# Two-layer transformer block on eight cores: later weights loaded earlier, V's round trip issued by GpSimd

## The chip, the cores and the metric

One Trainium2 chip, all 8 cores, one program on each. The time is the device time of the slowest core, in microseconds. Before the change the median of three runs is 376.1 us (375.69, 376.1 and 384.5).

## What is computed

Two layers over an input of 4 sequences of 1024 tokens of 256 features, 16 heads of 16. Layer 0 is a full (not causal) attention beside a soft decision tree; layer 1 is a causal attention beside a mixture of 8 experts with a shared one:

```
xn = _layernorm(x, axis=-1)
x = x + _L0_attn_ref(xn, W_qkv, b_qkv, W_out, b_out) + _L0_ffn_ref(xn, Wq, routers, leaf_keys, leaf_values, Wout_w, Wout_b)
xn = _layernorm(x, axis=-1)
x = x + _L1_attn_ref(xn, ...) + _L1_ffn_ref(xn, ...)

# layer 0: heads attend to heads of the same token
scores = jnp.einsum('bshd,bsgd->bshg', q, k) / np.sqrt(D_K)
attn = jax.nn.softmax(scores, axis=-1)
context = jnp.einsum('bshg,bsgd->bshd', attn, v)
# the tree: leaf probabilities are products of gates sigmoid(q @ routers.T), eight levels deep
ret = leaf_prob @ leaf_values
```

The layer 0 attention runs among the 16 heads of one token, so every token has its own 16x16 matrix of scores.

## The kernel before

Two cores share a sequence. A core takes 1024 tokens as 8 tiles of 128 for layer 0 and owns 4 of them for layer 1. Every engine walks one list, `ORDER`, that is written out by `orders()`: `ALONE` (the first six tiles of layer 0 and part of the seventh), `BESIDE` (the rest of layer 0, the experts and the projections of layer 1), then `LAST` and `END` (the causal attention). An engine skips the events that do not concern it; all waits are semaphores, and an instruction that waits holds everything behind it on its engine or queue.

In layer 0, `slot(i)` works on tile i: `max0(i)` scores tile i on TensorE (L1172) and takes row maxima on VectorE (L832); `neg0(i)` makes the negated maxima; `exp0(i-1)` scores tile i-1 again (L1191, L1192) and takes exponentials on ScalarE (L1004); `ctx0(i-2)` divides the context of tile i-2 (VectorE L842 and L843, ScalarE L1020); `qk0` (L1114, L959, L963) and `split0` project Q and K of a later chunk of two tiles and split them into three bf16 parts on VectorE (L800 to L802); `vg0(i+1)` projects V and the gates of tile i+1 (ScalarE L989 writes V into `Vt`, L991 and L993 the gates); `pv0(i-1)` multiplies by V (L1200) and evacuates (L1009); `tree0(i+1)` grows the tree on GpSimd (L681 to L689, 16 small operations, the last of which raises `leaf_ready`). ScalarE's `vg0(j)` waits for `leaf_ready` of tile j-1, since the gates have one buffer.

Rows have to become columns by way of DRAM, four times a tile. All but one of these transfers are issued by SP in the order of the list:

- `split0` stores the parts of Q and of K of a chunk (L554, two transfers of 384 KB, each 3072 runs of 128 bytes) and `stack0(i)` loads one tile of them (L524, six transfers). `max0` waits for the landing.
- `vg0` stores V of a tile (L587, 128 KB as 2048 runs of 64 bytes) and `vload0` waits for that store and loads it back (L592, 256 KB as 128 runs of 2 KB). `pv0` waits for it. Before the first store of each of the two V buffers in DRAM they are filled with ones (L560).
- `pv0` stores the context (ScalarE's queue, L1013) and `cload0` waits for that store and loads it (L597). `ctx0` waits for it.

Weights: SP's preamble loads those of layer 0 (L534 to L548). `wload0` (L601), behind slot 0, loads the output projection of layer 0 and the weights of layer 1, 1.26 MB; ScalarE rounds them (L982) and VectorE makes the low parts (L733), both in `weights0(3)`, which stands in slot 2 between `neg0(2)` and `exp0(1)`. `wload` (L518, `load_expert`) loads an expert of 768 KB: experts 0 and 1 behind slots 2 and 3. `WH` and `WL` split expert 0 behind slot 3 (ScalarE L1033, GpSimd L704), expert 1 behind slot 4.

GpSimd issues four transfers before the change, in the preamble alone (L639 twice, L640 and L656).

Of the kernel before, what the change touches and what calls it, by code (L numbers as in the profile page):

```python
# [35 lines left out]
H, DK = 16, 16  # L36
# [201 lines left out]
def orders():  # L238
# [7 lines left out]
    for i in range(OWN + 2):  # L246
        alone += slot(i) + ([("wload0", 0, 0)], [], [("wload", 0, 0)], [("wload", 0, 1)], [], [])[i]
        if i >= WW:
            n = i - WW
            alone += [("wload", 0, n + 1)] * (n > 0) + [("WH", 0, n), ("WL", 0, n)]  # L250
# [47 lines left out]
def build(nc, x, rows, w_qkv, b_qkv, w_out, b_out0, wq, routersT, leafT, woutT, wout_b, w_kqv, b_kqv, b_cols, w_o,  # L298
          b_o, router_w, w_gate, w_up, w_down, out):
    ctx = ExitStack()  # L300
    with ctx:
# [8 lines left out]
        rw_s = sb("rw_s", [P, KD, E])  # L310
# [198 lines left out]
        def _(sp):  # L509
# [38 lines left out]
            sp.dma_start(xs[:, OWN:TB, :], xv[:, OWN:TB, :]).then_inc(s["others_loaded"], 16)  # L548

            for kind, g, n in ORDER:  # L550
# [30 lines left out]
                elif kind == "vg0":  # L581
                    sp.wait_ge(s["v0_ready"], n + 1)
                    if n < 2:
                        sp.wait_ge(s[f"ones_stored{n}"], 16)
                    else:
                        sp.wait_ge(v0_loaded[n % 2], 16 * (n // 2))
                    sp.dma_start(scr_v0[n % 2, :, :, :, 0:DK].rearrange("g t c d -> (t c) g d"), Vt[n % 2]).then_inc(v0_stored[n % 2], 16)  # L587
                elif kind == "vload0":
                    sp.wait_ge(v0_stored[n % 2], 16 * (n // 2 + 1))
                    if n >= 2:  # L590
                        sp.wait_ge(s["c0_done"], n - 1)
                    sp.dma_start(V0[n % 2].rearrange("p c d -> p (c d)"), scr_v0[n % 2].rearrange("g t c d -> (g t) (c d)")).then_inc(v0_loaded[n % 2], 16)  # L592
# [6 lines left out]
                elif kind == "wload0":  # L599
                    for dst, src in ((wout_s, w_out), (w1_s, w_kqv), (wo_s, w_o), (rw_s[:, :, :], router_w)):  # L600
                        sp.dma_start(dst, wv(src)).then_inc(s["w_loaded"], 16)  # L601
# [32 lines left out]
        def _(pool):  # L634
            G = nc.gpsimd
# [8 lines left out]
            def power(at, n, count):  # L644

                pool.wait_ge(s["var_ready"], count)
                G.tensor_tensor(rstd[:, at:at + n], var[:, at:at + n], half[:, 0:n], ALU.pow).then_inc(s["rstd_ready"], 1)  # L647
# [47 lines left out]
            for kind, g, n in ORDER:  # L695
                if kind == "stats0":
                    power(OWN, OWN, 3)
                elif kind == "stats1":
                    power(TB + n, 1, 4 + n)
                elif kind == "tree0":  # L700
                    grow_tree(n)
                elif kind == "WL" and n < WW:
# [693 lines left out]
```

## Time and profile before

| | |
|---|---|
| median of three runs | 376.1 us |
| profiled execution, its own time | 374.37 us |
| its span, slowest core (core 5) | 372.6 us |
| cores' spans | 365.3 to 372.6 us |
| TensorE busy | 295.3 us, 79% of the span |
| VectorE / ScalarE / GpSimd busy | 222.2 / 170.8 / 116.8 us |
| DMA moved | 39.09 MB in 81408 packets, 58037 of them under 512 bytes |
| chain that ended last, by engine | PE 51%, DVE 14%, DMA 13%, issue 8%, SP's queue 6% |

Times are microseconds from the start of the span of core 5. The page names engines PE (TensorE), PEld (its weight load), DVE (VectorE), ACT (ScalarE), POOL (GpSimd) and SP; SPq and POOLq are their queues. The DMA share is the mean busy share of the core's 16 DMA engines in a stretch.

### The profile page before, as it was taken

The page shows a single profiled execution, that of the slowest core. Times are in us where ns is not written, and L with a number is a line of the kernel's source. Part 1 is how long each engine was busy: PE and PEld are TensorE (multiplying, and loading weights), DVE is VectorE, ACT ScalarE, POOL GpSimd, SP SyncE. Part 2 cuts the span into 40 slices and gives each one's busy share as a digit, 9 for nine tenths or more (in the row PEclk, how much of TensorE's full clock was granted, in tenths as well). Part 3 has the DMA queues.
Part 4 walks back from the last instruction along what each step waited for, and adds up shares of the span by engine and source line. Part 5 has one row for each costly group of instructions (what it writes and reads, how often), then busy time and mean ns, then how long its engine had stood idle before and what let it go on. Part 6 is the DMA issues. An engine that isn't in the chain of part 4 may idle for free.

```text
span 372.6 us, 6132 instructions; the slowest of 8 cores (365.3 to 372.6 us)
## 1 busy us (share of the span) xinstructions
PE 295.3 (79%) x2228; PEld 223.0 (60%) x2228; DVE 222.2 (60%) x466; ACT 170.8 (46%) x322; POOL 116.8 (31%) x207
## 2 busy tenths in 40 slices
PE   1354690978297639999999999998988889898984
PEld 0353690968296629878887888955654344444353
DVE  4173380677269636475388598489675858676023
ACT  3051162475057415164554466324135647565760
POOL 4043144005433571447166663335350000000000
PEclk9995696698889857899999999999999989999996
DMA  8548898759886999305253436980006700000001
GB/s 154 103 90 179 141 111 192 174 100 117 200 159 143 153 203 213 69 6 141 73 124 114 113 106 193 184 270 30 0 0 125 149 2 4 0 2 0 2 2 56
DMA packets 81408, 39.09 MB, mean 105 GB/s; under 512 B 58037, under 2 KB 76090, under 8 KB 80994
## 3 DMA queue, kind: packets, MB, share of 16 engines
q1 hardware_dynamic: 78850, 34.99, 46.2%
q10 hardware_dynamic: 2304, 3.67, 4.1%
q8 instruction: 18, 0.29, 0.3%
q0 software_dynamic: 224, 0.03, 0.1%
q14 instruction: 12, 0.10, 0.1%
HBM read 29.32 MB, written 9.22 MB: 103 GB/s over the span
## 4 chain that ended last, share of the span: by engine, by line
PE 51%; DVE 14%; DMA 13%; issue 8%; SPq 6%; ACT 6%; POOL 1%; ACTq 1%; POOLq 0%
PE PS L1114 25%; DMA scr_qk<-piece 6%; PE PS L1313 5%; PE PS L1276 4%; PE PS L1300 4%; DVE nmp L903 3%; PE PS L1172 3%; DMA piece<-scr_qk 3%; DVE piece L733 2%; DMA piece<-scr_c 2%; SPq L524 2%; DMA piece<-in_b_o 2%; SPq L543 2%; PE PS L1191 2%; ACT piece L959 1%
## 5 line engine op out<-in xcount | busy, mean ns | idle before, releaser
L1114 PE MATMUL PS<-xb,piece 128*128 128x512 f32 (+1 forms) x336 | 81.0, 389 | 7.8 <-DVE xb L733 7.5
L903 DVE TENSOR_REDUCE nmp<-PS 128x1 f32<-128x512 f32 (+1 forms) x96 | 53.5, 596 | 27.6 <-PE PS L1279 25.1
L1114 PEld LDWEIGHTS PS<-xb,piece 128*128 128x128 f32 x336 | 59.3, 207 | 17.9 <-DVE xb L733 7.9
L1094 ACT ACTIVATE piece<-PS 128x1024 f32<-128x1024 f32 (+3 forms) x64 | 42.5, 706 | 19.6 <-PE PS L1303 11.1
L1114 PE MATMUL PS<-piece,piece 128*128 128x512 f32 (+1 forms) x216 | 44.9, 351 | 0.0
L1172 PE MATMUL PS<-piece,piece 104*128 104x128 bf16 x128 | 16.8, 296 | 31.6 <-DMA piece<-scr_qk 22.0
L832 DVE TENSOR_REDUCE nm<-PS 128x4 f32<-128x512 f32 x32 | 20.0, 684 | 34.6 <-PE PS L1172 34.6
L720 POOL TENSOR_TENSOR piece<-piece,piece 128x512 fp32r<-128x512 f32 x20 | 30.1, 1505 | 32.9 <-ACT piece L1060 32.9
L1114 PEld LDWEIGHTS PS<-piece,piece 128*128 128x128 f32 x216 | 34.3, 191 | 4.8
L1172 PEld LDWEIGHTS PS<-piece,piece 104*128 104x128 bf16 x128 | 14.0, 121 | 33.2 <-issue 24.8
L1276 PE MATMUL PS<-piece,piece 103*128 103x512 bf16 (+1 forms) x96 | 31.7, 356 | 1.7 <-DVE nmp L903 1.5
L1300 PE MATMUL PS<-piece,piece 103*128 103x512 bf16 (+3 forms) x128 | 29.4, 303 | 1.7 <-ACT piece L1066 0.9
L1191 PE MATMUL PS<-piece,piece 104*128 104x128 bf16 x128 | 25.9, 295 | 4.6 <-ACT piece L998 4.6
L716 POOL TENSOR_TENSOR piece<-piece,piece 128x512 f32<-128x512 f32 x16 | 21.2, 1324 | 23.7 <-DVE piece L878 23.7
L733 DVE TENSOR_TENSOR piece<-piece,piece 128x128 fp32r<-128x128 f32 (+3 forms) x26 | 20.4, 810 | 11.1 <-ACT piece L1033 9.5
L1192 PE MATMUL PS<-piece,pick 128*128 128x128 bf16 x128 | 25.7, 269 | 0.0
L1313 PE MATMUL PS<-piece,piece 128*32 128x512 f32 (+3 forms) x256 | 25.1, 452 | 0.3 <-ACT piece L1094 0.3
L1004 ACT ACTIVATE piece<-PS 128x512 f32<-128x512 f32 x32 | 18.4, 599 | 12.7 <-PE PS L1192 12.2
L1276 PEld LDWEIGHTS PS<-piece,piece 103*128 103x128 bf16 x96 | 9.4, 98 | 23.4 <-DVE nmp L903 13.7
L1055 ACT ACTIVATE piece<-PS 128x512 f32<-128x512 f32 x20 | 11.9, 597 | 23.6 <-PE PS L1114 21.7
L647 POOL TENSOR_TENSOR rstd<-var,half 128x1 f32<-128x1 f32 (+2 forms) x11 | 7.1, 645 | 49.6 <-DVE var L743 49.5
L1033 ACT CAST piece<-piece 128x1536 fp32r<-128x1536 f32 x10 | 14.8, 1480 | 13.1 <-DMA piece<-in_w_down 9.7
(150 smaller groups left out, 527.2 us busy)
## 6 DMA issues: line engine op xcount, KB each, us to landing
scr_qk<-piece SPq DMA_DIRECT2D x8, 384.0 KB, 7.0
piece<-scr_qk SPq DMA_DIRECT2D x16, 192.0 KB, 3.9
piece<-in_w_gate SPq DMA_DIRECT2D x10, 256.0 KB, 3.9
piece<-in_w_up SPq DMA_DIRECT2D x10, 256.0 KB, 4.3
piece<-in_w_down SPq DMA_DIRECT2D x10, 256.0 KB, 4.8
piece<-scr_qk SPq DMA_DIRECT2D x16, 128.0 KB, 4.1
piece<-scr_v SPq DMA_DIRECT2D x8, 256.0 KB, 3.9
piece<-scr_cmb ACTq DMA_DIRECT2D x8, 256.0 KB, 3.5
```

Of the source, the lines that this page charges most:

```text
L716: G.tensor_tensor(h, h, cb[r % 2], ALU.mult).then_inc(s["hf_ready"], 1)
L720: G.tensor_tensor(HR[n % NHR][:, 1, :], HS[n % NHS], HR[n % NHR][:, 0, :].bitcast(F32), ALU.subtract).then_inc(s["hlow_ready"], 1)
L733: return V.tensor_tensor(to, whole, high.bitcast(F32), ALU.subtract)
L903: V.tensor_reduce(nmp[:, hh, i, part:part + 1], PS[:, BANK[event], 0:a_width(i, part)], AX.X, ALU.max).then_inc(s["a_maxed"], 1)
L1094: A.activation(PT[n % 2][:, 2 * p:2 * p + 2, 0:w], PS[:, 2 * p:2 * p + 2, 0:w], ACT.Exp, scale=SCALE).then_inc(s["p_ready"], 1)
L1114: last = M.matmul(to, left(a, k), right(z, k), start=start and n == 0, stop=stop and n + 1 == len(passes))
L1172: last = M.matmul(PS[:, BANK[event], c * P:(c + 1) * P], quad_columns(QS0, ROWS_0, n, c), quad_columns(KS0, ROWS_0, n, c), start=True, sto ...
L1191: M.matmul(to, quad_columns(KS0, ROWS_0, n, c), quad_columns(QS0, ROWS_0, n, c), start=True, stop=False)
L1192: last = M.matmul(to, pick[:, Q4 * c + b:Q4 * c + b + 1].to_broadcast([P, P]), nrT[j % 2], start=False, stop=True)
L1276: last = M.matmul(PS[:, BANK[event], 0:w], QS[g][0:ROWS_1, hh, i * P:(i + 1) * P], KS[g][0:ROWS_1, hh, part * C:part * C + w], start=True, ...
L1300: last = M.matmul(PS[:, hh, 0:C - q0], KS[g][0:ROWS_1, hh, n * P:(n + 1) * P], QS[g][0:ROWS_1, hh, q0:C], start=True, stop=not own)
L1313: last = M.matmul(PS[32 * hh:32 * hh + 32, CTX_BANK, q0:C], vaug[:, n, g * G4 + hh, :], PT[n % 2][:, hh, 0:C - q0], start=n == 0, stop=n = ...
```

## The change

Four weight transfers move from behind slot 0 into SP's preamble. The loads of experts 0 and 1 move from behind slots 2 and 3 to behind slots 0 and 1. The store and the load of V are taken from SP's part of the program and put into GpSimd's, the store ahead of the tile's tree and the load behind it, with the same waits. No computation changes, and the programs of TensorE, VectorE and ScalarE hold the same instructions in the same order.

```diff
-        alone += slot(i) + ([("wload0", 0, 0)], [], [("wload", 0, 0)], [("wload", 0, 1)], [], [])[i]
+        alone += slot(i) + ([("wload", 0, 0)], [("wload", 0, 1)], [], [], [], [])[i]
@@ SP, preamble
             sp.dma_start(xs[:, OWN:TB, :], xv[:, OWN:TB, :]).then_inc(s["others_loaded"], 16)
+            for dst, src in ((wout_s, w_out), (w1_s, w_kqv), (wo_s, w_o), (rw_s[:, :, :], router_w)):
+                sp.dma_start(dst, wv(src)).then_inc(s["w_loaded"], 16)
@@ SP, the loop over ORDER
-                elif kind == "vg0":
-                    sp.wait_ge(s["v0_ready"], n + 1)
-                    if n < 2:
-                        sp.wait_ge(s[f"ones_stored{n}"], 16)
-                    else:
-                        sp.wait_ge(v0_loaded[n % 2], 16 * (n // 2))
-                    sp.dma_start(scr_v0[n % 2, :, :, :, 0:DK].rearrange("g t c d -> (t c) g d"), Vt[n % 2]).then_inc(v0_stored[n % 2], 16)
-                elif kind == "vload0":
-                    sp.wait_ge(v0_stored[n % 2], 16 * (n // 2 + 1))
-                    if n >= 2:
-                        sp.wait_ge(s["c0_done"], n - 1)
-                    sp.dma_start(V0[n % 2].rearrange("p c d -> p (c d)"), scr_v0[n % 2].rearrange("g t c d -> (g t) (c d)")).then_inc(v0_loaded[n % 2], 16)
-                elif kind == "wload0":
-                    for dst, src in ((wout_s, w_out), (w1_s, w_kqv), (wo_s, w_o), (rw_s[:, :, :], router_w)):
-                        sp.dma_start(dst, wv(src)).then_inc(s["w_loaded"], 16)
@@ GpSimd, the loop over ORDER
+                elif kind == "vg0":
+                    pool.wait_ge(s["v0_ready"], n + 1)
+                    if n < 2:
+                        pool.wait_ge(s[f"ones_stored{n}"], 16)
+                    else:
+                        pool.wait_ge(v0_loaded[n % 2], 16 * (n // 2))
+                    G.dma_start(scr_v0[n % 2, :, :, :, 0:DK].rearrange("g t c d -> (t c) g d"), Vt[n % 2]).then_inc(v0_stored[n % 2], 16)
                 elif kind == "tree0":
                     grow_tree(n)
+                elif kind == "vload0":
+                    pool.wait_ge(v0_stored[n % 2], 16 * (n // 2 + 1))
+                    if n >= 2:
+                        pool.wait_ge(s["c0_done"], n - 1)
+                    G.dma_start(V0[n % 2].rearrange("p c d -> p (c d)"), scr_v0[n % 2].rearrange("g t c d -> (g t) (c d)")).then_inc(v0_loaded[n % 2], 16)
```

SP's queue at the end of the preamble, before (`xs` is the input, `scr_own` constant rows, `scr_qk` the parts of Q and K, the last row the first store of ones):

```order
L547 DMA piece_53<-scr_own 8x64x32
L548 DMA xs<-in_x 128x4x256
L554 DMA scr_qk<-piece_57 128x24x64
L554 DMA scr_qk<-piece_58 128x24x64
L560 DMA scr_v<-piece_59 128x512
```

and now:

```order
L547 DMA piece_53<-scr_own 8x64x32
L548 DMA xs<-in_x 128x4x256
L550 DMA piece_110<-in_w_out 128x2x256
L550 DMA piece_117<-in_w_kqv 128x2x768
L550 DMA piece_111<-in_w_o 128x2x256
L550 DMA rw_s<-in_router_w 128x2x8
L556 DMA scr_qk<-piece_57 128x24x64
L556 DMA scr_qk<-piece_58 128x24x64
```

The four weight transfers stand between the last input and the first store of Q and K.

SP's queue from the last load of tile 2's stack to the first load of tile 3's, before:

```order
L524 DMA piece_121<-scr_qk 16x4x512
L601 DMA piece_110<-in_w_out 128x2x256
L601 DMA piece_117<-in_w_kqv 128x2x768
L601 DMA piece_111<-in_w_o 128x2x256
L601 DMA rw_s<-in_router_w 128x2x8
L587 DMA scr_v<-piece_63 128x16x16
L597 DMA piece_70<-scr_c 128x12x32
L592 DMA piece_59<-scr_v 128x512
L524 DMA piece_120<-scr_qk 48x4x512
```

and now (`piece_97` takes expert 0):

```order
L524 DMA piece_121<-scr_qk 16x4x512
L518 DMA piece_97<-in_w_gate 128x2x256
L518 DMA piece_97<-in_w_up 128x2x256
L518 DMA piece_97<-in_w_down 128x2x256
L587 DMA piece_70<-scr_c 128x12x32
L524 DMA piece_120<-scr_qk 48x4x512
```

Ahead of the load of the context stand an expert's three loads instead of four weights and V's store; V's load is gone from behind it.

GpSimd at the end of tile 0's tree, before:

```order
L688 TENSOR_TENSOR piece_81<-piece_80,piece_73 128x128
L689 TENSOR_TENSOR piece_81<-piece_80,piece_81 128x128
L647 TENSOR_TENSOR rstd<-var,half 128x4
L681 TENSOR_TENSOR piece_74<-one,piece_73 128x1
L682 TENSOR_TENSOR piece_74<-one,piece_73 128x1
```

and now:

```order
L675 TENSOR_TENSOR piece_81<-piece_80,piece_73 128x128
L676 TENSOR_TENSOR piece_81<-piece_80,piece_81 128x128
L700 DMA piece_59<-scr_v 128x512
L634 TENSOR_TENSOR rstd<-var,half 128x4
L693 DMA scr_v<-piece_64 128x16x16
L668 TENSOR_TENSOR piece_74<-one,piece_73 128x1
L669 TENSOR_TENSOR piece_74<-one,piece_73 128x1
```

Tile 0's load of V stands between the tree and the next power, and tile 1's store of V ahead of tile 1's tree.

## Rows read from the trace of the kernel before

**Rows 1.** Windows: start:end, length, each engine's busy time, PEclk, DMA share, GB/s
```profile
19.00:26.00 7.00, 5.21 (x25) 4.45 (x23) 5.25 (x8) 5.31 (x13) 3.07 (x7) 1.00 0.29 75
62.00:66.00 4.00, 0.00 (x0) 0.03 (x1) 0.00 (x0) 0.00 (x0) 0.00 (x0) 0.50 0.91 222
137.00:160.00 23.00, 22.74 (x189) 20.60 (x190) 12.84 (x30) 7.15 (x17) 10.08 (x21) 0.78 0.60 125
160.00:245.00 85.00, 84.07 (x504) 69.14 (x503) 58.69 (x106) 43.92 (x78) 42.22 (x32) 1.00 0.49 124
```

**Rows 2.** Chain that ended last, in order of time: start, length, what
```profile
13.04 6.62 DMA piece<-in_b_o
...
27.13 6.21 DMA scr_qk<-piece
...
86.82 7.90 DMA scr_qk<-piece
...
99.82 7.09 DMA piece<-scr_c
...
120.41 9.05 DMA scr_qk<-piece
```

**Rows 3.** SP's queue, timeline: start, length of issuing, line, transfer, count
```profile
16.13 2.90 SPq L548 DMA_DIRECT2D xs<-in_x  x1
25.34 3.28 SPq L554 DMA_DIRECT2D scr_qk<-piece  x2
...
49.07 4.33 SPq L554 DMA_DIRECT2D scr_qk<-piece  x2
...
99.31 0.41 SPq L587 DMA_DIRECT2D scr_v<-piece  x1
```

**Rows 4.** DMA issues by transfer: count, KB each, median us to landing
```profile
piece<-in_w_kqv SPq DMA_DIRECT2D x1, 768.0 KB, 5.8
...
xs<-in_x SPq DMA_DIRECT2D x1, 512.0 KB, 11.3
```

**Rows 5.** VectorE, timeline, with the idle time before and what ended it
```profile
71.24 0.69 DVE L733 TENSOR_TENSOR piece<-piece,piece 128x512 fp32r<-128x512 f32 x1 [1.21 <-ACT piece L982]
72.62 1.76 DVE L733 TENSOR_TENSOR w_r<-piece,w_r 128x1536 fp32r<-128x1536 f32 x1 [0.68 <-ACT w_r L982]
...
74.98 0.94 DVE L842 RECIPROCAL piece<-piece 128x128 f32<-128x128 f32 x1
...
89.76 0.42 DVE L843 TENSOR_TENSOR piece<-piece 128x256 f32<-128x256 f32 x1
...
106.94 0.95 DVE L842 RECIPROCAL piece<-piece 128x128 f32<-128x128 f32 x1 [1.56 <-DMA piece<-scr_c]
107.92 1.74 DVE L843 TENSOR_TENSOR piece<-piece 128x256 f32<-128x256 f32 x1
```

**Rows 6.** ScalarE, timeline: V's evacuations, the weights' rounding, the projection of Q
```profile
55.11 0.37 ACT L989 COPY piece<-PS 128x256 f32<-128x256 f32 x1 [1.64 <-POOL piece L689]
...
70.58 0.62 ACT L982 CAST piece<-piece 128x512 fp32r<-128x512 f32 x1 [10.56 <-DMA rw_s<-in_router_w]
...
90.89 0.38 ACT L989 COPY piece<-PS 128x256 f32<-128x256 f32 x1
...
110.37 1.15 ACT L959 ACTIVATE piece<-PS,bcols 128x128 f32<-128x128 f32 x4
```

**Rows 7.** TensorE, timeline: the projection of Q and K in slot 4
```profile
106.49 3.11 PE L1114 MATMUL PS<-xb,piece 128*128 128x256 f32 x24
```

**Rows 8.** GpSimd, timeline: tile 1's tree, first and last of 16, and an expert's split
```profile
49.44 0.24 POOL L681 TENSOR_TENSOR piece<-one,piece 128x1 f32<-128x1 f32 x1 [10.52 <-ACT piece L993]
...
54.54 0.46 POOL L689 TENSOR_TENSOR piece<-piece,piece 128x128 f32<-128x128 f32 x1
...
105.88 3.50 POOL L704 TENSOR_TENSOR piece<-piece,piece 128x1536 fp32r<-128x1536 f32 x1 [5.02 <-ACT piece L1033]
```

**Rows 9.** One line: GpSimd's transfers of 64 runs, ns min/median/max of issuing
```profile
L639 POOL DMA_DIRECT2D scr_own<-in_rows x2: 532/638/745, 1.3 to 2.0; - x2
```

## The prediction

> **What bounds the kernel now.** I read the windows first. From 137 us on TensorE is all but full: 22.74 of 23 us busy, then 84.07 of 85 [rows 1]. Nothing in the change touches work from there on except that it starts earlier or later, so the change is worth what it moves in the first 137 us, and that shift goes through to the end whole. In those 137 us I read the chain of waits: it runs through round trips by way of DRAM. The store of the parts of Q and K takes 6.21, 7.90 and 9.05 us of it in three of its four turns, and a load of the context 7.09 us once [rows 2]. Between them stand short pieces of VectorE and ScalarE. So four places matter: the start of the first store (25.34) and of the second (49.07) [rows 3], slot 2, where the weights are rounded and split, and slot 4, where VectorE waits for the context. SP's queue, ScalarE's and VectorE's timelines give these places their prices. GpSimd is busy 117 of 373 us, so it looks free; whether it is, is asked below.
>
> **The change part by part.** The terms are made against the profiled execution, 374.37 us with a span of 372.6; its median stands at 376.1, 1.7 above, and I add the sum to both.
>
> *Weights in the preamble.* Four transfers, 256 + 768 + 256 + 8 KB or 1.32 MB, join SP's queue right behind the last input, whose issuing ends at 19.03, and ahead of the first store of Q and K, issued at 25.34 [rows 3]. SP waits for that moment anyway, so there are 6.3 us for the issuing of four, which hide it. The data may not be: a queue's transfers land in order here, as the bias row of 1 KB that took 6.62 us behind the larger ones shows [rows 2]. At 222 GB/s, the rate of the window in which these weights move now, 1.32 MB are 5.9 us; that is the upper end, and the 768 KB alone land after 5.8 [rows 1, 4]. For the lower end: the DMA engines are busy 0.29 of 19 to 26 us [rows 1], which leaves 5.0 us; the weights need 5.9 at share 0.91, or 5.4; so 0.4 us would be left over. But the free time is not freely usable: in that same stretch 512 KB of input needed 11.3 us to land [rows 4], from 16.13 to about 27.4. I take **+3.0**, the middle, with 0.4 to 5.9.
>
> *V's store off SP, ahead of the second store of Q and K.* The parts wait for nothing else there; an issue like the one at 99.31 takes 0.41, with its gap 0.45 [rows 3]: **-0.45**. V's loads, which SP issues behind the pair of stores, blocked nothing: SP waits for those stores anyway.
>
> *Weights gone from slots 0 to 2.* ScalarE waits 10.56 us for the last of them (until 70.58) [rows 6]. Most of this is no gain: `exp0(1)` behind it waits for scores that TensorE makes only after tile 2's stack has landed. VectorE's low parts stand behind `neg0(2)`, which ends 1.21 us ahead of 71.24 either way, and their own work stays. With the rounding done early only the idle time ahead of two of them goes, 1.21 + 0.68 [rows 5], so `ctx0` (74.98) starts 1.9 earlier: **-1.9**. For this its load of the context must land by 73.1 (74.98 - 1.89). It stood behind 1.32 MB and V's store; it now stands behind 768 KB, 3.5 us at 222 GB/s instead of 5.9, and is issued some 1.5 us sooner. The cover is enough.
>
> *Experts loaded in slots 0 and 1.* In slot 4 VectorE waits 1.56 us for the context, whose transfer was behind an expert and V's store; that wait goes. GpSimd's split of expert 0 (L704, 105.88, 3.50 us [rows 8]) moves to about 101, because ScalarE no longer waits for the expert; VectorE's L843, which took 1.74 us beside it and 0.42 without it [rows 5], gets back 1.3. Together 2.9, but the next link, ScalarE's L959 at 110.37, also needs the first half of TensorE's 24 matmuls, 106.49 + 3.11/2 = 108.05 [rows 6, 7]: **-2.3**. What is late next is TensorE itself. The expert's bytes are late for nobody at their new places.
>
> *V's traffic meets Q's and K's.* SP's queue kept V's store behind the pair of stores; GpSimd's does not. V of tile 2 is ready at 55.5, tile 4's at 91.3 [rows 6], tile 6's in like manner near 128, each inside a flight of a pair (issued at 49.07 and some 9 us on its way like the others; 86.8 to 94.7; 120.4 to 129.5 [rows 2, 3]). V's store has 2048 runs against the pair's 6144, one third of 7.9 us or 2.6 if it is served wholly in front. It can at most take what is left of the flight and its own length: 2.6 + 2.6 + 1.5 = 6.7 in all; nothing if the engines had room. Queues share, and V's store has a late start; I take 0.7 each, rounded to **+2.0**, with 0 to 6.7. The loads of V, 128 long runs, fall into it too and are inside these bounds.
>
> *GpSimd's time.* Let g be what a store of V costs GpSimd. Its nearest row has 64 runs and takes 0.53 to 0.75 us [rows 9]; if that were all fixed cost, g is 0.53; if it were all per run, 0.532/64 x 2048 = 17 us. The store of tile 1 stands ahead of a tree of 5.6 us (49.44 to 55.00) [rows 8], for which ScalarE's next V waits already, 1.64 us [rows 6]. V is ready 0.8 us before the gates, so g up to 0.8 costs nothing and more delays ScalarE by g - 0.8, which the slack of the context's load in slot 2 (it lands some 3 us before 73.1) still hides up to g = 4. I take g near the fixed end, under 4: **0**. GpSimd also waits for the store's landing ahead of the load, but the tree lies in between and covers 5 us.
>
> A rule of the Trainium skill (SBUF — State Buffer, "Who interferes with whom") speaks against this move: GpSimd and VectorE share a pair of SBUF ports, and descriptors of GpSimd's transfers are written through it, so one engine holds the other off. Here L843's 0.42 against 1.74 us beside L704 shows such a hold for an arithmetic operation; no row shows it for a transfer. By that rule the sum would grow by up to g at the second split of Q and K, near 49 us.
>
> **Sum:** 3.0 - 0.45 - 1.9 - 2.3 + 2.0 = +0.35 us. 374.4 becomes 374.7, the median 376.1 becomes 376.5.
>
> **The rivals.**
> *A, the forecast:* gains in slots 2 and 4 are paid back in the preamble and in the stores: 376.5, own range 371 to 381. Chance 0.55.
> *B, the weights and V's traffic find room:* 0.4 - 0.45 - 1.9 - 2.3 = -4.2, or 371.9. For it: share 0.29 around 19 to 26. Against it: the 11.3 us of the input in the same stretch. Chance 0.17; 2% needs another 3.3 us, say 0.08.
> *C, on the other side, GpSimd becomes the bound:* per tile it would do store g, tree 5.6, expert's split 3.5, power 0.55, V's load about 0.6, in all 10.2 + g. The pitch of a slot is (120.41 - 86.82)/2 = 16.8 us [rows 2]. So it decides from g = 6.6. At g = 10 each of slots 4 to 7 is 3.4 us longer, 14 in all: 390. For it: 2048 runs are 32 times the largest count that a row shows. Against: those rows look like a fixed cost, the same from first to last. Chance 0.2.
> *D, the two DMA terms at their upper ends:* 5.9 + 6.7 - 4.65 = +8.0, or 384. Chance 0.08.
>
> **How the numbers follow.** About 2%, or 7.5 us, is what a measurement of this kernel tells from no change. Faster: B's tail, 0.08. Slower: most of C (0.15) and half of D (0.04), 0.19. Same: 0.73. The range of 370 to 388 leaves out B's tail below and the larger half of C above, under 0.2 together. The predicted time is A's.
>
> **What would show each step.** The first store of Q and K: the chain's `scr_qk` piece that begins at 27.13 would land near 36 instead of 33.3; if it lands by 34, the preamble term is wrong. Slot 2: L982 runs near 60 us without a wait for `in_router_w`, and L842 starts about 1.9 us nearer to `neg0(2)`'s last operation. Slot 4: no wait of L842 for `scr_c`, L843 under 0.6 us, L704 ahead of both. V's traffic: second to fourth store of Q and K on the chain longer than 9.7, 7.9 and 9.05 us. GpSimd: its V stores under 4 us each, and ScalarE's L989 not idle for L676, the tree's last line then; idle times of many microseconds there are rival C. I would be wrong by most if g is large, or if the weights pass the waiting input in the preamble.

## The result and the profile after

| | before | changed |
|---|---|---|
| median | 375.89 us | 380.07 us |
| all runs | 373.38 to 384.5 us, 4 runs | 378.8 to 381.49 us, 4 runs |
| profiled execution: its own time, span | 374.37, 372.6 us | 379.23, 377.5 us (core 1) |
| mean of the eight cores' spans in it | 370.3 us | 373.9 us |

The ratio is 1.0148, 95% interval [1.0094, 1.0201]: 1.5% slower, 5.6 us. The kernel is slower beyond noise, and the upper end of the interval touches the 2% that I called no change. The median is inside the range, 3.6 us above the number. The chip has a faster and a slower state: each ratio compares runs in the faster one, while medians take in every run, so the two can differ.

The page of the changed kernel, its head, one group of instructions (busy time, mean ns of one, idle time ahead) and DMA queues (packets, MB, share):

```profile
span 377.5 us, 6131 instructions; the slowest of 8 cores (370.1 to 377.5 us)
...
L693 POOL DMA_DIRECT2D scr_v<-piece x8 | 9.7, 1210 | 47.5 <-ACT piece L988 32.3
...
q1 hardware_dynamic: 61186, 31.84, 39.0%
q0 software_dynamic: 1248, 3.18, 4.4%
```

A store of V costs GpSimd 1.21 us, not 10: g is small, rival C is out. Lines moved: L693 is GpSimd's store of V, L700 its load, L556 was L554, and most lines of VectorE, ScalarE and TensorE are one lower.

Its chain of waits in order of time (start, length, what), against [rows 2]:

```profile
8.17 8.42 DMA piece<-in_b_o
...
25.25 13.96 DMA scr_qk<-piece
...
92.22 7.79 DMA scr_qk<-piece
...
103.28 4.00 DMA piece<-scr_qk
...
124.98 7.55 DMA scr_qk<-piece
...
135.70 7.21 DMA piece<-scr_qk
```

The first store of Q and K lands at 39.21 instead of 33.34. The later two, which V's store was to stretch, are no longer than before (7.79 and 7.55 against 7.90 and 9.05). The load of tile 6's stack behind the last of them is: 7.21 us, where the chain before has

```profile
131.88 5.25 DMA piece<-scr_qk
```

SP's queue in the preamble (start, length of issuing, line, transfer), against [rows 3], and the windows around it, against [rows 1]:

```profile
8.61 5.91 SPq L547 DMA_DIRECT2D piece<-scr_own  x2
14.56 2.19 SPq L548 DMA_DIRECT2D xs<-in_x  x1
16.80 4.74 SPq L550 DMA_DIRECT2D piece<-in_w_out  x1
21.58 0.46 SPq L550 DMA_DIRECT2D piece<-in_w_kqv  x1
...
23.82 10.56 SPq L556 DMA_DIRECT2D scr_qk<-piece  x2
```

```profile
14.00:19.00 5.00, 4.00 (x18) 4.00 (x19) 2.79 (x8) 1.94 (x5) 0.00 (x0) 1.00 0.44 126
19.00:26.00 7.00, 4.79 (x23) 4.03 (x22) 5.56 (x9) 3.57 (x9) 4.90 (x12) 1.00 0.54 94
```

The two broadcasts of constant rows (L547, 32 KB each in runs of 64 bytes, 8 partitions) take 5.91 us to issue on this core (1.9 to 5.9 over the eight, 3.6 in the mean), the first weight behind the input 4.74, and the 1.32 MB do not fill the free time: the share is 0.54 at 94 GB/s (0.50 in the mean of the cores, 0.28 to 0.75).

VectorE at the end of the weights' split in slot 2 and in slot 4 (start, length, idle time in brackets), against [rows 5]:

```profile
76.52 0.69 DVE L732 TENSOR_TENSOR piece<-piece,piece 128x512 fp32r<-128x512 f32 x1
77.12 1.76 DVE L732 TENSOR_TENSOR w_r<-piece,w_r 128x1536 fp32r<-128x1536 f32 x1
...
111.68 0.94 DVE L841 RECIPROCAL piece<-piece 128x128 f32<-128x128 f32 x1
112.66 0.42 DVE L842 TENSOR_TENSOR piece<-piece 128x256 f32<-128x256 f32 x1
```

All three idle times (1.21, 0.68 and 1.56 us) are gone, and L842 takes 0.42 instead of 1.74. Those gains came.

VectorE shows an effect that the sum did not have. The split of tile 6's chunk, and GpSimd at the same time:

```profile
117.01 0.43 DVE L800 CAST piece<-piece 128x512 bf16<-128x512 f32 x1
...
118.08 0.69 DVE L799 TENSOR_TENSOR piece<-piece,piece 128x512 f32<-128x512 f32 x1
118.80 1.15 DVE L800 CAST piece<-piece 128x512 bf16<-128x512 f32 x1
119.98 0.69 DVE L801 TENSOR_TENSOR piece<-piece,piece 128x512 bf16<-128x512 f32 x1
```

```profile
118.51 1.21 POOL L693 DMA_DIRECT2D scr_v<-piece  x1 [7.63 <-ACT piece L988]
```

The second of two equal casts takes 1.15 instead of 0.43 us: it lies beside GpSimd's issuing of V's store. The subtraction at 118.08, for over half of its time beside the same issuing, keeps its 0.69.

This hold is real, but it isn't what delays the store of these parts. They are ready at 119.98 + 0.69 = 120.67, and the fourth store is issued at 124.21. In both kernels the third and the fourth store of Q and K stand on SP's queue behind the load of the context, which waits for ScalarE's store of the context to land. The chain goes that way. Before the third store (before, core 5):

```profile
82.91 0.44 ACTq L1013
83.38 0.46 ACTq L1013
83.86 1.74 DMA scr_c<-piece
...
86.05 0.72 SPq L554
```

and now (core 1):

```profile
87.58 0.44 ACTq L1012
88.05 1.17 ACTq L1012
89.25 1.77 DMA scr_c<-piece
...
91.46 0.72 SPq L556
```

The four issues of the context's store took together, on ScalarE's queue, before and now:

```profile
82.58 1.72 ACTq L1013 DMA_DIRECT2D scr_c<-piece  x4
```

```profile
87.26 2.44 ACTq L1012 DMA_DIRECT2D scr_c<-piece  x4
```

In all 14 kernels of this document and on all eight cores the parts are ready at least 3.1 us before their third and their fourth store is issued.

Where the time went, segment by segment along the path. Each number is the mean over the eight cores, worked out from the timelines of the profiled executions:

| segment | before | changed | difference | the prediction |
|---|---|---|---|---|
| start to issue of the first Q/K store | 23.95 | 25.51 | +1.56 | } +3.0 |
| its flight, to issue of tile 0's stack | 9.36 | 12.19 | +2.83 | } |
| to tile 0's maxima | 7.22 | 7.60 | +0.38 | 0 |
| to the second store | 8.35 | 7.63 | -0.72 | -0.45 |
| its flight | 9.02 | 8.97 | -0.05 | +0.7 |
| tile 2's stack to its maxima | 7.39 | 8.91 | +1.52 | 0 |
| to ScalarE's projection of Q (slot 2) | 10.48 | 8.35 | -2.13 | -1.9 |
| that to the third store | 8.87 | 9.72 | +0.85 | 0 |
| its flight | 8.09 | 8.06 | -0.03 | +0.7 |
| tile 4's stack to the projection in slot 4 | 16.75 | 14.50 | -2.25 | -2.3 |
| that to the fourth store | 9.15 | 9.71 | +0.56 | 0 |
| its flight | 8.67 | 8.06 | -0.61 | +0.7 |
| tile 6's stack to V of tile 7 | 15.88 | 17.42 | +1.54 | 0 |
| sum | | | +3.45 | +0.35 (the three 0.7 rounded to 2.0) |

The rows are from one execution of each kernel. Behind them next to nothing changes: the mean span is 3.6 us longer. The slowest cores of the two executions lie 4.9 us apart, the medians 4.2.

### The profile page after: what moved, and what is told of

Same layout as the page of the kernel before. It is cut to its first block, busy times and chain, and to the rows that moved or that the text cites. A ratio compares the mean times of both kernels' runs of the same rounds, so it can differ in the third digit from the quotient of the medians.

```text
span 377.5 us, 6131 instructions; the slowest of 8 cores (370.1 to 377.5 us)
## 1 busy us (share of the span) xinstructions
PE 293.5 (78%) x2228; PEld 221.7 (59%) x2228; DVE 222.8 (59%) x466; ACT 171.4 (45%) x322; POOL 132.0 (35%) x223
## 2 busy tenths in 40 slices
DMA packets 64767, 39.08 MB, mean 104 GB/s; under 512 B 41653, under 2 KB 59706, under 8 KB 64354
## 3 DMA queue, kind: packets, MB, share of 16 engines
q0 software_dynamic: 1248, 3.18, 4.4%
## 4 chain that ended last, share of the span: by engine, by line
PE 48%; DMA 21%; DVE 11%; ACT 7%; issue 5%; SPq 5%; ACTq 2%; POOL 2%
PE PS L1113 24%; DMA scr_qk<-piece 8%; PE PS L1312 5%; DMA piece<-scr_qk 4%; PE PS L1275 4%; PE PS L1299 4%; DMA piece<-scr_c 3%; DMA scr_c<-piece 3%; DVE nmp L902 3%; DMA piece<-in_b_o 2%; PE PS L1171 2%; ACT piece L958 2%; SPq L524 2%; DVE piece L732 2%; ACTq L1012 2%
## 5 line engine op out<-in xcount | busy, mean ns | idle before, releaser
L1113 PE MATMUL PS<-piece,piece 128*128 128x512 f32 (+1 forms) x216 | 45.7, 356 | 0.0
L1171 PE MATMUL PS<-piece,piece 104*128 104x128 bf16 x128 | 16.8, 297 | 36.5 <-DMA piece<-scr_qk 27.4
L1113 PEld LDWEIGHTS PS<-piece,piece 128*128 128x128 f32 x216 | 35.2, 197 | 4.7
L1171 PEld LDWEIGHTS PS<-piece,piece 104*128 104x128 bf16 x128 | 14.1, 121 | 38.0 <-issue 25.0
L732 DVE TENSOR_TENSOR piece<-piece,piece 128x128 fp32r<-128x128 f32 (+3 forms) x26 | 23.0, 908 | 10.0 <-ACT piece L1032 9.4
L693 POOL DMA_DIRECT2D scr_v<-piece x8 | 9.7, 1210 | 47.5 <-ACT piece L988 32.3
L1190 PEld LDWEIGHTS PS<-piece,piece 104*128 104x128 bf16 x128 | 15.8, 123 | 5.1 <-issue 5.0
```

Of the source, the lines that this page charges most:

```text
L732: return V.tensor_tensor(to, whole, high.bitcast(F32), ALU.subtract)
L1113: last = M.matmul(to, left(a, k), right(z, k), start=start and n == 0, stop=stop and n + 1 == len(passes))
L1171: last = M.matmul(PS[:, BANK[event], c * P:(c + 1) * P], quad_columns(QS0, ROWS_0, n, c), quad_columns(KS0, ROWS_0, n, c), start=True, sto ...
L1190: M.matmul(to, quad_columns(KS0, ROWS_0, n, c), quad_columns(QS0, ROWS_0, n, c), start=True, stop=False)
```

## The experiments

Each ratio is to the kernel before, run on the same chip beside it, with its 95% interval.

**e1_weights_preamble.** The kernel before with the four weights in the preamble, nothing else.

```diff
-        alone += slot(i) + ([("wload0", 0, 0)], [], [("wload", 0, 0)], [("wload", 0, 1)], [], [])[i]
+        alone += slot(i) + ([], [], [("wload", 0, 0)], [("wload", 0, 1)], [], [])[i]
@@ SP, preamble, behind xs
+            for dst, src in ((wout_s, w_out), (w1_s, w_kqv), (wo_s, w_o), (rw_s[:, :, :], router_w)):
+                sp.dma_start(dst, wv(src)).then_inc(s["w_loaded"], 16)
```

> Only the four weight transfers move into the preamble; the experts stay behind slots 2 and 3, V stays on SP. Theory 1 (the preamble's bytes stand ahead of the first store of Q and K): the first max0 starts 4 to 5 us later than before, as in the changed kernel; of this slot 2 gives back about 2 (1.9 on VectorE), so the time is 2 to 3 us above the kernel before. Theory 2 (the changed kernel lost its time to V's traffic on GpSimd's queue, and the late first store is only its symptom): first max0 within 1 us of before, time 2 us below before.

Measured: 378.01 us, 1.0080 [1.0049, 1.0111], +3.0 us. Tile 0's maxima start 5.4 us late, slot 2 gives back 2.2 (10.48 to 8.32). So this part alone loses, where I had +3.0 - 1.9 = +1.1.

**e2_experts_early.** The kernel before with the experts behind slots 0 and 1, the weights where they were.

```diff
-        alone += slot(i) + ([("wload0", 0, 0)], [], [("wload", 0, 0)], [("wload", 0, 1)], [], [])[i]
+        alone += slot(i) + ([("wload0", 0, 0), ("wload", 0, 0)], [("wload", 0, 1)], [], [], [], [])[i]
```

> Only the loads of experts 0 and 1 move, to behind slots 0 and 1; the four weights stay behind slot 0, ahead of expert 0. Theory 1: slot 4 gains 2.3 us (no wait of L842 for the context, L843 not beside GpSimd's split), but tile 0's context load now stands behind 768 KB more, 3.5 us at 222 GB/s, and lands some 1.8 us after the weights' low parts are done: net -0.5 us, within 1 us of the kernel before. Theory 2 (the expert's place does not matter): no change, and slot 4 as before.

Measured: 374.85 us, 0.9994 [0.9966, 1.0022]. Slot 4 gains: from tile 4's first score to the projection 7.2 us instead of 9.4. But in slot 2 the context's load now stands behind weights and an expert (VectorE, timeline):

```profile
75.51 0.95 DVE L842 RECIPROCAL piece<-piece 128x128 f32<-128x128 f32 x1 [1.72 <-DMA piece<-scr_c]
```

A wait for the context of 1.72 us has come up there, where before there was none; slot 2 (10.48) becomes 11.78. The experts' gain needs the weights gone from slot 0. The third store of Q and K loses another 1.2 us here: ScalarE's context store, with the second expert's loads issued some 5 us ahead of it, lands later (2.34 us from the end of its issuing to SP's next issue, against 1.29 before, means of the cores).

**e3_v_on_gpsimd.** The kernel before with V's store and load on GpSimd, as in the diff of the change.

```diff
@@ SP, the loop over ORDER
-                elif kind == "vg0":
-                elif kind == "vload0":
@@ GpSimd, the loop over ORDER
+                elif kind == "vg0":
+                elif kind == "vload0":
```

> Only V's store and load move to GpSimd's queue. Theory 1: issuing of a store is 1.2 us and hidden; SP gains 0.45 us ahead of the second store of Q and K, and V's traffic falls into flights of Q and K's stores and stack loads and costs 1 to 3 us: time 0.5 to 2.5 us above before. Theory 2 (V on GpSimd is where all of the change's loss comes from): 4 us above before.

Measured: 378.97 us, 1.0095 [1.0066, 1.0124], +3.6 us, where I had -0.45 + 2.0 = +1.55.

**e4_weights_between.** The changed kernel, its weights issued behind the stacks of tiles 0 and 1, near 43 us.

```diff
+    alone += [...] + [("stack0", 0, j) for j in first] + [("wload0", 0, 0)]
@@ SP, preamble
-            for dst, src in ((wout_s, w_out), (w1_s, w_kqv), (wo_s, w_o), (rw_s[:, :, :], router_w)):
-                sp.dma_start(dst, wv(src)).then_inc(s["w_loaded"], 16)
```

> The changed kernel with one thing else: the four weight transfers are issued behind the loads of tiles 0 and 1's stacks (near 43 us) instead of in the preamble. There SP waits 5 us for the next parts, and the DMA engines were 0.4 busy in the kernel before. Theory 1: the first max0 is back at the time of before (4 to 5 us earlier than in the changed kernel), the slot 2 and slot 4 gains stay, so 3 to 5 us faster than the changed kernel and 0 to 1 us below the kernel before, if the weights are gone before the second store of Q and K. Theory 2 (V's traffic is the cause): as slow as the changed kernel.

Measured: 374.94 us, 1.0000 [0.9975, 1.0025]. Tile 0's maxima start 1.0 us late instead of 4.8, slot 2 keeps its gain (8.44), and V's cost on GpSimd eats it: tile 2's stack to its maxima 9.04.

The parts add up within their intervals of about 1 us each: 3.0 + 0.0 + 3.6 = 6.6 us against 5.6 measured for all (2 us either way). Two terms are larger than I had them. The next two kernels take up the first.

**e5_broadcasts_last.** e1 with one more edit: the two broadcasts of constant rows go behind the input and the weights.

```diff
+            sp.dma_start(xs[:, OWN:TB, :], xv[:, OWN:TB, :]).then_inc(s["others_loaded"], 16)
+            for dst, src in ((wout_s, w_out), (w1_s, w_kqv), (wo_s, w_o), (rw_s[:, :, :], router_w)):
+                sp.dma_start(dst, wv(src)).then_inc(s["w_loaded"], 16)
             for stack_, src in ((QS0, rows_q0), (KS0, rows_k0)):
                 to = stack_[0][ROWS:ROWS_0, 0, :, :, :].rearrange("p c h t -> p (c h) t")
                 sp.dma_start(to, src.unsqueeze(1).to_broadcast([TG, Q4 * H, UT])).then_inc(s["own_loaded"], 16)
-            sp.dma_start(xs[:, OWN:TB, :], xv[:, OWN:TB, :]).then_inc(s["others_loaded"], 16)
```

> e1's kernel (weights in the preamble, nothing else) with one thing else: SP's two broadcasts of constant rows (L547, 8 partitions, 64 runs of 64 bytes each) are issued behind the last input and the weights instead of ahead of them. Theory 1 (the broadcasts' short runs on few DMA engines hold up what stands behind them, and so the free DMA time from 19 to 26 us could not be used): the weights land earlier and the first max0 is no more than 2 us later than before, against 5.4 in e1; time 2 to 4 us below e1. Theory 2 (the preamble is short of bandwidth, whatever the order): the first max0 is 5 us late as in e1, time as e1.

Measured: 372.35 us, 0.9952 [0.9926, 0.9978]. Against e1 the same bytes cost 1.3% less. SP's queue and the windows of this kernel:

```profile
11.96 0.40 SPq L545 DMA_DIRECT2D xs<-in_x  x1
12.40 1.44 SPq L547 DMA_DIRECT2D piece<-in_w_out  x1
13.88 1.35 SPq L547 DMA_DIRECT2D piece<-in_w_kqv  x1
...
16.86 4.38 SPq L550 DMA_DIRECT2D piece<-scr_own  x2
```

```profile
14.00:19.00 5.00, 2.22 (x10) 2.22 (x11) 2.38 (x9) 0.73 (x2) 0.00 (x0) 1.00 0.86 249
19.00:26.00 7.00, 6.48 (x32) 5.71 (x30) 5.76 (x8) 4.81 (x13) 4.08 (x9) 1.00 0.76 230
```

Input and weights are issued by 16.8 instead of 23.8 and move at 249 and 230 GB/s, where the changed kernel has 126 and 94. Tile 0's maxima start 0.5 us later than before, not 5. Over the eight cores the last weight is issued by 17.1 us here and by 25.5 in the changed kernel, and the DMA share from 14 to 19 us is 0.87 against 0.41. The broadcasts themselves take as long to issue in either place (means of 3.8 and 3.6 us). Two things aren't taken apart: the broadcasts have short runs and also go onto only 8 partitions, and no kernel moves them without the weights, so part of the gain of this kernel over the one before can be the input's, which is issued earlier too.

**e6_broadcasts_last_experts.** e5 with the experts behind slots 0 and 1; V stays on SP.

```diff
-        alone += slot(i) + ([], [], [("wload", 0, 0)], [("wload", 0, 1)], [], [])[i]
+        alone += slot(i) + ([("wload", 0, 0)], [("wload", 0, 1)], [], [], [], [])[i]
```

> e5's kernel with the experts' loads behind slots 0 and 1, as in the changed kernel; V stays on SP. If theory 1 of e5 holds: e5 minus the 2 us that slot 4 gives back in e2, that is 2 to 4 us below the kernel before. If theory 2 holds: 1 us above the kernel before.

Measured: 371.81 us, 0.9919 [0.9884, 0.9954], 3.0 us less than before and the fastest of those that move the whole of V. With the broadcasts out of the way the weights' move gains (e5). The experts' move adds 1.2 us more, which the intervals of e5 and e6 don't separate from nothing; slot 4 does gain its 2 us in the timelines (16.04 to 13.93).

**e7_v_store_on_gpsimd** and **e8_v_load_on_gpsimd.** The kernel before with one half of V's round trip on GpSimd, the other on SP.

```diff
@@ e7: SP to GpSimd
+                elif kind == "vg0":      # GpSimd: the waits and the store of V
@@ e8: SP to GpSimd
+                elif kind == "vload0":   # GpSimd: the waits and the load of V
```

> Only V's store moves to GpSimd's queue, its load stays on SP at its old place. Theory 1 (the store, which now falls into the flights of Q and K's parts, costs the time): 2 to 4 us above before, as e3 (3.6). Theory 2 (the load costs it): within 1 us of before.

> Only V's load moves to GpSimd's queue, its store stays on SP. Theory 1 (the store costs the time): within 1 us of before. Theory 2 (the load costs it): 2 to 4 us above before, as e3.

Measured: store 377.53 us, 1.0068 [1.0036, 1.0099]; load 376.11 us, 1.0069 [1.0039, 1.0099]. Each half costs about as much (together 1.4%, more than the 0.95% of both in e3, so they don't simply add), and not by the same road. VectorE's second split cast before the fourth store and GpSimd's rows, of e7:

```profile
114.52 1.17 DVE L801 CAST piece<-piece 128x512 bf16<-128x512 f32 x1
```

```profile
114.23 1.23 POOL L699 DMA_DIRECT2D scr_v<-piece  x1 [5.04 <-ACT piece L989]
```

and of e8, the same cast, then VectorE's L752 beside an expert's split:

```profile
115.11 0.43 DVE L801 CAST piece<-piece 128x512 bf16<-128x512 f32 x1
...
141.21 2.68 DVE L752 TENSOR_SCALAR piece<-xs,mv,rstd 128x256 f32<-128x256 f32 x1
```

```profile
139.60 0.62 POOL L701 DMA_DIRECT2D piece<-scr_v  x1 [1.39 <-DMA scr_v<-piece]
140.25 3.47 POOL L704 TENSOR_TENSOR piece<-piece,piece 128x1536 fp32r<-128x1536 f32 x1
```

With the store on GpSimd the cast is held (1.17 for 0.43 us), but the parts again wait 3.4 us or more for their turn. What is late on the path is ScalarE's store of the context: its issuing is 2.31 us in slot 2 and 1.91 in slot 4, where it is 1.64 with V's store on SP (means of the cores). Also the loads of tile 2's and tile 6's stacks reach their maxima 0.8 and 1.3 us later. With the load on GpSimd the cast and the context's store are as before, but GpSimd first waits 1.39 us for V's store, then issues 0.62, and the 3.5 us of L704 begin that much later, on top of L752, which takes 2.68 for 0.40. In the timelines of all cores the VectorE time lost beside L704 is 5.6 us a core before, 5.7 in e7 and 7.0 in e8; of this L752 has 0.4, 0.2 and 2.5. In e8 tile 6's maxima start with their stack as before (+0.2) and V of tile 7 follows 1.4 us late; in e7 it is the other way round (+1.3 and +0.1).

**e9_after_broadcasts_last.** The changed kernel with the edit of e5.

> The changed kernel, with one edit: SyncE's two broadcasts of constant rows are issued behind the last of the inputs and the weights that the preamble loads. Theory 1 (two causes that add: the broadcasts ahead of the added weights, and V on GpSimd's queue, some 3.6 us): the first piece's softmax starts within 1.5 us of the kernel before, the time falls 4 to 6 us against the changed kernel's 380.1, to 373 to 376. Theory 2 (the weights' bytes themselves cost the preamble's time): the first softmax starts over 3 us late, as in the changed kernel, and the time stays at 378 to 381.

Measured: 374.94 us, 1.0047 [1.0013, 1.0080], 1.0% or 3.8 us below the changed kernel's ratio. Tile 0's maxima start 0.5 us late. The first theory of the two holds; the gain is just short of its 4 to 6 us.

**e10_after_v_on_sync.** The changed kernel with V back on SP.

> The changed kernel with V's stores and loads back on SyncE's queue: weights in the preamble and experts early alone. Theory 1 (V's cost adds to the preamble's): 3 to 4 us below the changed kernel, 376 to 377.5, that is 1 to 3 us above the kernel before. Theory 2 (the late preamble covers V's cost): within 1 us of the changed kernel, over 379.

Measured: 373.79 us, 1.0017 [0.9984, 1.0051]. The first theory again, with V's cost larger than it said: 1.3% or 4.9 us here, not 3 to 4, and 1.3% between e6 and e9 as well, against 0.95% alone. The intervals, 0.3 to 0.5% on each ratio, don't separate the two. Without V's move the change is worth nothing either way.

**e11_thin_v_sync** and **e12_thin_v_gpsimd.** V's store writes one of its 16 groups, its load fetches 32 columns.

```diff
-   ...rearrange("g t c d -> (t c) g d"), Vt[n % 2])
+   ...rearrange("g t c d -> (t c) g d")[:, 0:1, :], Vt[n % 2][:, 0:1, :])
-   V0[n % 2].rearrange("p c d -> p (c d)"), scr_v0[n % 2].rearrange("g t c d -> (g t) (c d)"))
+   V0[n % 2].rearrange("p c d -> p (c d)")[:, 0:32], scr_v0[n % 2].rearrange("g t c d -> (g t) (c d)")[:, 0:32])
```

> The kernel before with V's traffic cut to a sixteenth: the store writes one of the 16 groups (128 runs of 64 bytes), the load fetches 32 columns; both on SyncE's queue. Most of V is not moved, so the values are computed from what lies in the buffers. Base for the next run. If V's bytes share time with Q and K on SyncE's queue, 1 to 5 us below the kernel before; if they are hidden, within 1 us of it.

> The same thin V traffic (a sixteenth of the bytes, most of V not moved), issued by GpSimd's queue. Theory 1 (V's cost on GpSimd's queue is its bytes in flight beside the loads and stores of Q and K): within 1 us of the thin kernel on SyncE's queue. Theory 2 (the cost is GpSimd's order, its waits or its own issue time): 3 us or more above it, as with the whole of V.

Measured: thin on SP 370.27 us, 0.9912 [0.9880, 0.9944]; thin on GpSimd 373.86 us, 0.9952 [0.9911, 0.9993]. Thin V on SP is 0.9% or 3.3 us below the kernel before: V's bytes cost time on SP's queue as well. The two ratios lie 0.4% or 1.5 us apart, between the two theories and with intervals that overlap, so the times alone don't show a cost of GpSimd's order. The timelines show what is left. Of e12, VectorE and GpSimd at a split and near 132 us:

```profile
109.01 0.49 DVE L801 CAST piece<-piece 128x512 bf16<-128x512 f32 x1
...
132.54 3.98 DVE L752 TENSOR_SCALAR piece<-xs,mv,rstd 128x256 f32<-128x256 f32 x1
```

```profile
108.72 0.56 POOL L694 DMA_DIRECT2D scr_v<-piece  x1 [5.04 <-ACT piece L989]
...
132.23 0.63 POOL L701 DMA_DIRECT2D piece<-scr_v  x1
132.88 3.48 POOL L704 TENSOR_TENSOR piece<-piece,piece 128x1536 fp32r<-128x1536 f32 x1
```

and of e11, the same two:

```profile
135.28 0.40 DVE L752 TENSOR_SCALAR piece<-xs,mv,rstd 128x256 f32<-128x256 f32 x1
```

```profile
131.66 3.48 POOL L704 TENSOR_TENSOR piece<-piece,piece 128x1536 fp32r<-128x1536 f32 x1
```

With 128 runs instead of 2048 the store's issuing is 0.56 us, the cast beside it is all but free (0.49), and up to tile 6 the two thin kernels start every tile within 0.8 us of each other. Then, on this core, L704 lies on top of L752 and costs it 3.6 us; in e11 it ends just before. Over the eight cores L752 loses 2.1 us in e12 and 0.8 in e11 (0.4 in the kernel before), and V of tile 7 follows tile 6's maxima 1.0 us later in e12 than in e11. ScalarE's store of the context takes 1.64 us to issue in both. So of V's cost the part that goes with the bytes is gone, and a part from GpSimd's order stays.

The segments that separate the kernels (means over eight cores):

| V's store on | Q's projection (slot 2) to third store | slot 4 to fourth store | tile 2's stack to its maxima | issuing of the context's store, slot 2 | slot 4 |
|---|---|---|---|---|---|
| SP: before, e1, e2, e5, e6, e8, e10, e11 | 8.86 to 8.94; e2 10.02 | 9.13 to 9.33 | 7.11 to 7.61 | 1.63 to 1.75 | 1.63 to 1.64 |
| GpSimd, thin: e12 | 8.84 | 9.12 | 7.37 | 1.64 | 1.64 |
| GpSimd, whole: e3, e4, e7, e9, changed | 9.68 to 9.73 | 9.71 to 9.96 | 8.21 to 9.38 | 2.31 to 2.35 | 1.91 to 2.11 |

## Why the prediction was right or wrong

Likeliest case and sign: the forecast was rival A, two gains paid back by two losses. The two gains came at their places and in their sizes. Of the two losses the one in the preamble came at its place and larger; the other, V's, came larger and at other places than I had it. That the median still fell inside the range is luck as far as V goes: its +2.0 and its 0 to 6.7 stood for a mechanism that doesn't show.

*Weights in the preamble, +3.0: mis-sized.* 1.56 + 2.83 = +4.4 us at the issue of the first stack, and 3.3 to 5.4 at tile 0's maxima over the three executions with this preamble (e10, changed, e1). Inside my bounds of 0.4 to 5.9, but I took the middle without asking what made the free share unusable. I had the row, the input's 11.3 us [rows 4]. e5 and e9 answer it: with the broadcasts behind them, the weights leave tile 0's maxima only 0.5 us late. So most of the cost is their place in SP's queue behind two transfers in runs of 64 bytes. The 0.5 is against a kernel with the broadcasts in front; what the bytes cost by themselves, against one with the broadcasts last and no weights, was not run. Rival B's +0.4 came about in a kernel whose broadcasts stand last.

*V's store off SP, -0.45:* -0.72 in the table, -0.6 to -0.7 in each kernel with V's store on GpSimd. Not taken apart further.

*Weights gone from slots 0 to 2, -1.9:* -2.13, and 8.3 to 8.4 us in every kernel with early weights, wherever the broadcasts and V stand. Right. The cover that I asked for (the context's load lands early enough) was there; e2 shows the price when it isn't.

*Experts in slots 0 and 1, -2.3:* -2.25. Right, with its reason: no wait for the context, 0.42 for L842.

*V's traffic meets Q's and K's, +2.0: the place was wrong and the size too small.* I put 0.7 us into each of three flights of Q's and K's stores. In the changed kernel these are 0.05, 0.03 and 0.61 us shorter than before, so V's store beside them costs nothing that shows. V's move costs 3.6 us alone (net of the 0.45) and 4.9 on top of the rest, in three other places.

- ScalarE's store of the context. Its issuing grows from 1.64 to 2.31 us in slot 2 and to 2.11 in slot 4, and it lands 0.2 and 0.1 us later; the load of the context and, behind it on SP's queue, the third and fourth store of Q and K wait for it. That is the +0.85 and +0.56 of the table, and I had both at 0. It goes away with V's bytes (e12) and with the store back on SP, and it needs only the store (e7). It is not GpSimd's issuing itself: that is over at 85.81 + 1.18 = 86.99, and the long issue of ScalarE begins at 88.05, with V's store still on its way. Why a store on SP's queue at nearly the same moment doesn't do it, no run shows.
- Tile 2's stack reaches its maxima 1.5 us later. That goes away with V's bytes (e12) and with the load alone (e8), and is small with the store alone (e7, 0.8), so I read it as V's load and store in flight beside the stack's load, which no run isolates further.
- Around tile 6 (+1.54): 0.9 us until its maxima, which the store alone brings too (e7, 1.3), and 0.6 behind them, where GpSimd's order counts: V's load and its wait ahead of L704 push the expert's split onto VectorE's L752 near 140 us (1.6 us lost there against 0.4 before; e8 and e12 show it larger).

VectorE's held cast, which looks like the cause, is off the path at the third and fourth store, as shown above. It is held at 22 of the 24 later splits (three on each core), 2.75 casts or 1.96 us a core in the changed kernel, and at none of these splits in a kernel without V's whole store on GpSimd. Only at the second store, where SP waits for the parts themselves, can it delay a transfer, and there the flight isn't longer (-0.05). The same slack holds a gain that nobody took: the third and fourth store could be issued some 3.3 us sooner if they stood ahead of the context's load on SP's queue. That was not tried, and what the context's load would lose by it is open.

*GpSimd's time, 0: right for ScalarE's wait for the tree, wrong around tile 6,* where GpSimd's order costs the 0.6 us above. g is 1.21 us, and ScalarE's next V waits 2.36 us for the tree instead of 1.64 [rows 6], which is hidden:

```profile
62.28 0.37 ACT L988 COPY piece<-PS 128x256 f32<-128x256 f32 x1 [2.36 <-POOL piece L676]
```

My sign for this (no idle time of ScalarE behind the tree) was badly put, since there was one already. The prediction had g's effect on VectorE in the paragraph on the port, as up to g at one split, near 49 us, and left it out of the sum. It is 0.72 us where the cast meets the issuing, and it meets it at nearly every later split, but no row of the table shows it on the path. The Trainium skill's rule (SBUF — State Buffer, "Who interferes with whom") agrees with this trace to the kind of instruction: by it a cast can take the shared pair whole and a two-input operation of VectorE takes only its reading side, while writing descriptors needs the other. Here the cast grew from 0.43 to 1.15 us and the subtraction beside the same issuing kept 0.69. The rule's other half, that a reading instruction of GpSimd holds operations of VectorE that have two inputs in SBUF or use both ports, agrees with L752's 3.98 for 0.40 us beside L704 (e12).

*Rival C* fell with g, *rival B* with the preamble. *Rival D*, both DMA terms at their upper ends for +8.0, was the nearest of the others: 4.4 and 3.6 to 4.9 instead of 5.9 and 6.7.

Open: why V's store on GpSimd's queue lengthens ScalarE's issuing; which of V's transfers delays the stacks' loads; whether V's move really costs more beside early experts (1.3%) than alone (0.95%), which the intervals leave open; and whether holding L704 back behind L752 would pay, which was not tried.

## What to carry to other kernels

A stretch in which the DMA engines are a third busy is free only if the queue that is to use it isn't stuck behind something: look at what stands ahead in that queue, and try transfers in many short runs behind the long ones (tile 0's maxima 0.5 us late instead of 5 for the same 1.3 MB here). An idle engine that issues a transfer can cost more than its own time: ask what other engines issue while that transfer is on its way, and what every later GpSimd instruction is pushed onto. An operation that takes longer beside something isn't yet a cause: look whether what depends on it was waiting for it. The cast grew by 0.72 us here, with over 3 us to spare. Moving part of a change alone can show nothing (the experts, e2) because its gain needs the other part.

## What was not expected of the hardware

- Two transfers of 32 KB in runs of 64 bytes onto 8 partitions take 3.6 us to issue (mean of the cores in the changed kernel), and with the input and the weights queued behind them the share of the DMA engines is 0.41 from 14 to 19 us and 0.50 from 19 to 26. Behind the weights they take 3.8 us, and the shares are 0.87 and 0.66 (e5). The input's own issue behind them takes 2.8 us, ahead of them 0.5.
- ScalarE's four issues of the context's store (48 KB each) take 1.64 us, and 2.3 with a store of 2048 runs from GpSimd's queue on its way; the same store from SP's queue leaves them at 1.64.
- GpSimd's queue moves V in fewer packets. Its queue q0 has 1248 of them for 3.18 MB, and the core's total falls from 81408 to 64767, by about the 8 x 2048 runs of V's stores. The median landing got longer all the same:

```profile
scr_v<-piece POOLq DMA_DIRECT2D x8, 128.0 KB, 6.5
```

  against 5.1 us for the same store on SP's queue before (5.5 to 6.5 over the kernels with the whole store on GpSimd, 4.0 to 5.1 over those with it on SP). The Trainium skill (DMA: Bandwidth & Descriptors, "Issuing engines are not separate DMA queues") says that another issuing engine saves only sequencer time, as the transfers share the same DMA engines; here it saved 0.4 us of SP's per store and made the kernel 3.6 us slower (e3).
- The price of issuing on GpSimd grows slowly with the runs: 0.53 to 0.75 us for 64 runs [rows 9], 0.56 for 128, 1.21 for 2048, or, from the last two, (1.21 - 0.56) / 1920 = 0.34 ns a run.
